# Attention outputs carried to the projection's layout by DMA instead of TensorE transposes

**Profiler page.** One profiled execution on the slowest core, in us unless ns is written; L12 is line 12 of the kernel. 1 busy time (PEld: TensorE's weight loads), 2 busy tenths in 40 slices (PEclk: granted clock), 3 DMA queues, 4 the chain that ended last, 5 costly groups with the idle time before them and its releaser, 6 DMA issues.

```text
span 437.7 us, 8612 instructions
## 1 busy us (share of the span) xinstructions
PE 415.2 (95%) x2572; PEld 128.0 (29%) x2572; DVE 353.4 (81%) x429; ACT 326.2 (75%) x675; POOL 43.1 (10%) x132
## 2 busy tenths in 40 slices
PE   6989899999999999999999999999999999999996
PEld 6641222222222222222222222222222233344442
DVE  5969999899999999999999999999999815344342
ACT  1463288898889898889889888889898889633332
POOL 3037301400000000001000000000000000000000
PEclk9999999999999999999999999999999999999999
DMA  5295350020002001100200020002000430032220
GB/s 158 58 264 143 101 189 0 5 57 14 21 3 54 21 14 34 34 18 0 54 14 18 0 54 14 19 11 57 18 1 2 170 121 24 26 96 77 70 68 24
DMA packets 25578, 23.28 MB, mean 53 GB/s; under 512 B 3778, under 2 KB 22724, under 8 KB 25428
## 3 DMA queue, kind: packets, MB, share of 16 engines
q1 hardware_dynamic: 25120, 22.81, 18.1%
q10 hardware_dynamic: 436, 0.20, 0.2%
HBM read 14.30 MB, written 7.36 MB: 49 GB/s over the span
## 4 chain that ended last, share of the span: by engine, by line
PE 62%; DVE 16%; issue 11%; ACT 8%; DMA 1%; ACTq 1%; DVEq 1%
PE ps L1094 22%; DVE negmax L864 13%; PE ps L1039 12%; PE ps L1062 10%; ACT probs L693 7%; PE ps L1122 6%; PE ps L1129 6%; DMA w_nat<-in_L_attn_w_v_dram 1%; PE ps L990 1%; PE ps L1114 1%; DVE o_rec L872 1%; PE ps L1106 1%; DVE xn L793 0%; PE ps L963 0%; PE ps L1173 0%
## 5 line engine op out<-in xcount | busy, mean ns | idle before, releaser
L864 DVE TENSOR_REDUCE negmax<-ps 128x1 f32<-128x1024 f32 x256 | 300.3, 1217 | 24.2 <-PE ps L1039 22.1
L693 ACT ACTIVATE probs<-ps 128x512 f32<-128x512 f32 x512 | 268.3, 604 | 33.4 <-PE ps L1062 32.1
L1062 PE MATMUL ps<-q_buf,k_buf 50*128 50x512 bf16 x512 | 159.8, 383 | 6.7 <-ACT probs L693 3.3
L1039 PE MATMUL ps<-k_buf,q_buf 48*128 48x512 bf16 x512 | 147.6, 381 | 7.0 <-DVE negmax L864 5.0
L1094 PE MATMUL ps<-probs,v_st 128*9 128x512 f32 x1024 | 133.9, 595 | 0.0
L1039 PEld LDWEIGHTS ps<-k_buf,q_buf 48*128 48x128 bf16 x512 | 35.8, 94 | 142.3 <-DVE negmax L864 96.1
L1062 PEld LDWEIGHTS ps<-q_buf,k_buf 50*128 50x128 bf16 x512 | 38.9, 93 | 62.3 <-ACT probs L693 51.4
L889 DVE TENSOR_TENSOR probs<-probs,gate_b 128x512 f32<-128x512 f32 x32 | 22.1, 693 | 34.5 <-ACT probs L671 34.5
L671 ACT ACTIVATE probs<-ps 128x512 f32<-128x512 f32 x32 | 19.1, 596 | 33.8 <-PE ps L1122 33.7
L1122 PE MATMUL ps<-h_t,w_sb 128*128 128x512 f32 x64 | 32.7, 596 | 0.2 <-ACT probs L693 0.2
L1129 PE MATMUL ps<-probs,w_sb 128*128 128x512 f32 x64 | 32.4, 592 | 0.0
(11 more groups left out here) (103 smaller groups left out, 176.9 us busy)
## 6 DMA issues: line engine op xcount, KB each, us to landing
w_sb<-in_L_ffn_w_dram SPq DMA_DIRECT2D x16, 256.0 KB, 2.8
q_buf<-q_rows SPq DMA_DIRECT2D x32, 96.0 KB, 2.1
k_buf<-k_rows SPq DMA_DIRECT2D x16, 192.0 KB, 3.3
gate_b<-gate_rows SPq DMA_DIRECT2D x1, 2048.0 KB, 7.2
q_rows<-split SPq DMA_DIRECT2D x3, 384.0 KB, 3.3
v_st<-v_all SPq DMA_DIRECT2D x8, 144.0 KB, 2.1
x_sb<-in_L_attn_x_dram SPq DMA_DIRECT2D x4, 256.0 KB, 5.0
q_buf<-mrow_sb SPq DMA_DIRECT2D x64, 2.0 KB
```

The source lines that it names most:

```text
L693: ac.activation(probs[:, kt % PRING, col_head(i, q, p), :], ps[:, ring_bank(i, q, "exp", p), :], ACT.Exp, scale=SCALE).then_inc(s["exp_don ...
L864: v.tensor_reduce(negmax[:, pair, par, t:t + 1], row_scores[m % 2].rearrange("p a k -> p (a k)"), AX.X, ALU.max, negate=True).then_inc(s[" ...
L1039: mm = pe.matmul(row_scores[m % 2][:, a, :], q_buf[buf][rows, pair, t * P:(t + 1) * P], k_buf[buf // 2][rows, pair, a * 512:(a + 1) * 512] ...
L1062: pe.matmul(ps[:, ring_bank(i, q, "exp", p), :], k_buf[buf // 2][rows, pair, kt * P:(kt + 1) * P], q_buf[buf][rows, pair, :], start=True, ...
```

**Timings so far.**

| what | value |
|---|---|
| time, median of 3 runs | 441.29 us (439.95 to 442.23) |
| the profiled execution | 439.67 us, span 437.7 us |
| busy: PE, DVE, ACT, POOL | 415.2, 353.4, 326.2, 43.1 us |
| granted TensorE clock | full (9 or more tenths in every slice) |
| turns of outputs on TensorE, first and last start | 84.4 and 380.1 us |
| last copy of the outputs' bank (L675) | 378.18 to 378.78 us |
| fourth gate product (L889) starts | 384.15 us |
| one group of the experts on TensorE, behind 385 us | 1.72 us |
| one issue of a small DMA on SyncE's queue (L379) | 611 ns |

**Task.**

```python
def reference(x, w_q, w_k, w_v, w_o, scores, expert_weights, expert_indices, w1, w2, bias, c, wmod):
    # x: 2 x 1024 x 128; 16 heads of 8; 8 experts, 128 -> 512 -> 128; 512 tokens' worth of expert indices
    mod = (silu(c) @ wmod).reshape(2, 6, 1, -1)
    sa, ca, ga, sb, cb, gb = (mod[:, n] for n in range(6))
    ga, gb = (sign(g) * maximum(abs(g), 0.25) for g in (ga, gb))
    h = layernorm(x) * (1 + ca) + sa
    q, k, v = (split_heads(h @ w.T) for w in (w_q, w_k, w_v))
    weights = softmax(einsum('bqhd,bkhd->bhqk', q, k) * 8 ** -0.5)
    x = x + ga * (einsum('bhqk,bkhd->bqhd', weights, v).reshape(2, 1024, 128) @ w_o.T)
    h = layernorm(x) * (1 + cb) + sb
    xs, tok = tokens_sorted_by_expert(h, expert_indices)          # the first 512 tokens, top 2 of 8
    ys = ragged_dot(gelu(ragged_dot(xs, w1, per_expert)), w2, per_expert) * expert_weights_sorted
    return x + gb * (zeros.at[tok].add(ys) + bias)
```

**Change tried.** TensorE's turns of the outputs and of the heads go, with ScalarE's, VectorE's and GpSimd's work on them. When a unit's bank has been copied to SBUF, SyncE's queue sends it to DRAM: for each of four heads one DMA with the 8 output rows and one with the sum's row, written 8 times. In the last pass two loads per chunk bring outputs and sums back with the 128 channels on the partitions. GpSimd divides chunks 0, 1 and 2 in place: an integer guess at the reciprocal, three Newton steps of three operations and a product, 11 operations of 128x512 per chunk, spread over the steps. VectorE inverts chunk 3's sums in four pieces between gate products and multiplies. Chunk 0 alone is projected before the second norm, chunk 1 seven steps into the tail, chunks 2 and 3 among the experts. The copy of a unit's bank waits until the sends of the unit before have landed. The ring keeps its order with one place skipped twice in 32 steps, the gates' load is issued at step 4 of the last pass instead of 11, and the stores of chunks 1 to 3 come behind the first reload of the expert weights.

```diff
--- before.py
+++ after.py
...
+        raw_rows = nc.dram_tensor("raw_rows", [HALVES, U // 2, QH * HD, CH], F32).ap()
+        sum_rows = nc.dram_tensor("sum_rows", [HALVES, U // 2, QH * HD, CH], F32).ap()
         x_sb = sb("x_sb", [P, NT, D])
...
+        rec = sb("rec", [P, CH])
+        rec_step = sb("rec_step", [P, CH])
+        two = sb("two", [P, 1])
...
+        HEADS_IN = {1: (0, 1), 2 * KT: (2,), 3 * KT: (3,)}
+        DIVIDE = {4: (0, 0, 1), 5: (0, 1, 3), 6: (0, 3, 4), KT: (0, 4, 6), KT + 1: (0, 6, 8), KT + 2: (0, 8, 10),
+                  KT + 3: (0, 10, 11), TAIL + 1: (1, 0, 11), 2 * KT + 1: (2, 0, 11)}
+        TAIL_PIECES = {TAIL + 1: ("proj", 0), TAIL + 5: ("norm", 0), TAIL + 7: ("proj", 1),
                        TAIL + 10: ("ff1", 0), TAIL + 12: ("expert", 0)}
...
+        SKIPS = (12, 28)
...
+            skips = [(q, "skip", 0)] if q % STEPS in SKIPS else []
+            return exps[:2] + maxima + skips + exps[2:]
...
+        def send_output(eng, u_next, half, g):
+            eng.wait_ge(s["acc_copied"], u_next)
+            for j in range(QH):
+                rows = slice(j * HD, (j + 1) * HD)
+                at = j * (P // QH)
+                eng.dma_start(raw_rows[half, g][rows, :], o_sb[at:at + HD, :]).then_inc(s["o_sent"], 16)
+                sums = o_sb[at + HD:at + VC, :].rearrange("p (o n) -> p o n", o=1).to_broadcast([1, HD, CH])
+                eng.dma_start(sum_rows[half, g][rows, :].rearrange("(o d) n -> o d n", o=1), sums).then_inc(s["o_summed"], 16)
+        def load_heads(eng, n):
+            b, half = n // HALVES, n % HALVES
+            groups = slice(b * (G // B), (b + 1) * (G // B))
+            eng.dma_start(heads_t[:, n, :], raw_rows[half, groups].rearrange("g r n -> (g r) n")).then_inc(hd_in[n], 16)
+            eng.dma_start(resid[:, n, :], sum_rows[half, groups].rearrange("g r n -> (g r) n")).then_inc(hd_in[n], 16)
...
             def step(i, q):
-                if type(i) is int and i > 0 and q == TAIL:
+                if type(i) is int and i > 0 and q == KT // 2:
                     sp.wait_ge(s["gate_spilled"], 16)
                     sp.dma_start(gate_b[:, :, :], gate_rows.rearrange("(o e) t -> o e t", o=1).to_broadcast([P, E, FT])).then_inc(s["gate_b_in"], 16)
+                if type(i) is int and i > 0 and q == TAIL + 1:
                     for n in range(2):
                         sp.dma_start(w1_sb[n][:, :], w1_v[:, n, :]).then_inc(s[f"w1_in{n}"], 16)
                         sp.dma_start(w2_sb[n][:, :, :], w2_v[:, n, :, :]).then_inc(s[f"w2_in{n}"], 16)
...
                 if start_of(i, q, LEAD_MB):
                     u, t, _ = stream(i, q, LEAD_MB)
                     send_max_rows(sp, u + 1, t, 1)
+                if start_of(i, q, LEAD_ACC):
+                    u, t, _ = stream(i, q, LEAD_ACC)
+                    send_output(sp, u + 1, t % 2, i * 2 + (q + LEAD_ACC) // KT // 2)
+                if type(i) is int and i > 0 and q in HEADS_IN:
+                    done = (i * STEPS + q + LEAD_ACC) // KT + 1
+                    sp.wait_ge(s["o_sent"], 16 * QH * done)
+                    sp.wait_ge(s["o_summed"], 16 * QH * done)
+                    for n in HEADS_IN[q]:
+                        load_heads(sp, n)
...
-            for n in range(1, NCH):
-                sp.wait_ge(s["x1_made"], n + 1)
-                sp.dma_start(out_rows[:, n * CT:(n + 1) * CT, :], res[:, n * CT:(n + 1) * CT, :]).then_inc(s["stored"], 16)
-            with sp.Fori(0, E // 2 - 1) as i:
+            def next_weights(i):
                 for n in range(2):
                     sp.wait_ge(s["ff1_mm"], (i * 2 + n + 1) * FB)
                     sp.dma_start(w1_sb[n][:, :], w1_v[:, i * 2 + n + 2, :]).then_inc(s[f"w1_in{n}"], 16)
                     sp.wait_ge(s["ff2_mm"], (i * 2 + n + 1) * FB)
                     sp.dma_start(w2_sb[n][:, :, :], w2_v[:, i * 2 + n + 2, :, :]).then_inc(s[f"w2_in{n}"], 16)
+            next_weights(0)
+            for n in range(1, NCH):
+                sp.wait_ge(s["x1_made"], n + 1)
+                sp.dma_start(out_rows[:, n * CT:(n + 1) * CT, :], res[:, n * CT:(n + 1) * CT, :]).then_inc(s["stored"], 16)
+            with sp.Fori(1, E // 2 - 1) as i:
+                next_weights(i)
             for n in range(2):
                 half = slice(n * CT // 2, (n + 1) * CT // 2)
                 sp.wait_ge(s["y_added"], n + 1)
...
                 pool.tensor_tensor(split[:, chunk, is_k, 2, :], resid[:, n % 4, :], split[:, chunk, is_k, 1, :],
                                    ALU.subtract).then_inc(s["part_low2"], 1)
...
+            def divide(n, a, b):
+                sums, bits = resid[:, n, :], rec[:, :].bitcast(I32)
+                for k in range(a, b):
+                    if n or k:
+                        pool.wait_ge(s["rec_ops"], n * 11 + k)
+                    if k == 0:
+                        pool.wait_ge(hd_in[n], 32)
+                        pool.tensor_scalar(bits, sums.bitcast(I32), -1, RECIP_BITS, ALU.mult, ALU.add).then_inc(s["rec_ops"], 1)
+                    elif k == 10:
+                        pool.tensor_tensor(heads_t[:, n, :], heads_t[:, n, :], rec[:, :], ALU.mult).then_inc(s["rec_ops"], 1)
+                    elif k % 3 == 1:
+                        pool.tensor_tensor(rec_step[:, :], sums, rec[:, :], ALU.mult).then_inc(s["rec_ops"], 1)
+                    elif k % 3 == 2:
+                        pool.wait_ge(s["two_made"], 1)
+                        pool.tensor_tensor(rec_step[:, :], two[:, 0:1].to_broadcast([P, CH]), rec_step[:, :], ALU.subtract).then_inc(s["rec_ops"], 1)
+                    else:
+                        pool.tensor_tensor(rec[:, :], rec[:, :], rec_step[:, :], ALU.mult).then_inc(s["rec_ops"], 1)
+            pool.memset(two[:, :], 2.0).then_inc(s["two_made"], 1)
             residual2(NP0)
             low2(NP0)
...
+                if type(i) is int and i > 0 and q in DIVIDE:
+                    divide(*DIVIDE[q])
...
             def copy_acc(u_next):
                 ac.wait_ge(s["value_mm"], PRING + KT * u_next)
+                if type(u_next) is not int or u_next > 1:
+                    ac.wait_ge(s["o_sent"], 16 * QH * (u_next - 1))
+                    ac.wait_ge(s["o_summed"], 16 * QH * (u_next - 1))
                 ac.activation(o_sb[:, :], acc, ACT.Copy).then_inc(s["acc_copied"], 1)
...
+            def last_reciprocal(t):
+                if t == 0:
+                    v.wait_ge(hd_in[NCH - 1], 32)
+                part = resid[:, NCH - 1, t * P:(t + 1) * P]
+                v.reciprocal(part, part).then_inc(s["rec_made"], 1)
+            def last_heads():
+                v.wait_ge(s["rec_made"], CT)
+                v.tensor_tensor(heads_t[:, NCH - 1, :], heads_t[:, NCH - 1, :], resid[:, NCH - 1, :], ALU.mult).then_inc(s["hd_made"], 1)
...
                 if piece == "proj":
                     add_projection(n)
+                if piece == "proj" and n == 0:
+                    second_norm()
                 if piece == "proj" and n == 1:
-                    second_norm()
-                if piece == "proj" and n == NCH - 2:
                     v.wait_ge(s["gate_b_in"], 16)
                     v.tensor_copy(credit[:, 2:3], ones[:, 0:1]).then_inc(s["gated"], FRING)
...
             gates(0, 3)
-            copy_heads(NCH - 1)
+            last_reciprocal(0)
             gates(0, 4)
+            last_reciprocal(1)
+            gates(0, 5)
+            add_projection(NCH - 2)
+            last_reciprocal(2)
+            gates(0, 6)
+            last_reciprocal(3)
+            gates(0, 7)
+            last_heads()
             add_projection(NCH - 1)
-            for n in range(5, 2 * FB):
-                gates(0, n)
             with v.Fori(1, E // 2) as i:
                 for n in range(2 * FB):
                     gates(i, n)
...
             def project_heads(n):
-                pe.wait_ge(s["hd_sb"], n + 1)
+                if n < NCH - 1:
+                    pe.wait_ge(s["rec_ops"], 11 * (n + 1))
+                else:
+                    pe.wait_ge(s["hd_made"], 1)
+                if n == 0:
+                    pe.wait_ge(s["max_done"], 2 + MT * U)
                 if n > 0:
                     pe.wait_ge(s["x1_made"], n)
                 for t in range(CT):
...
-            expert_step(0, 1, False)
-            pe.wait_ge(s["o_made"], U)
-            turn_heads(NCH - 1)
-            expert_step(0, 2, False)
+            pe.wait_ge(s["acc_copied"], U)
+            for n in range(1, 5):
+                expert_step(0, n, False)
+            project_heads(NCH - 2)
+            for n in range(5, 2 * FB):
+                expert_step(0, n, False)
             project_heads(NCH - 1)
-            for n in range(3, 2 * FB):
-                expert_step(0, n, False)
             with pe.Fori(1, E // 2 - 1) as i:
                 experts(i, False)
             experts(E // 2 - 1, True)
```

(66 more changed lines are left out.)

**Outcome.** New time over old: 0.9911, so faster.

The changed kernel takes 437.38 us (median of 6 runs, 436.42 to 437.82) against 441.62 us before (median of 6 runs, 438.62 to 442.23): a ratio of 0.9911, 95% interval 0.9887 to 0.9935. That is 4.2 us less, clear of the noise but under 2%, and not the 11 us that were forecast. The profiled execution's span is 435.0 us, 2.7 us under that of before.

A forecast was written before the change was run, and what follows sets the result against it. VectorE's row maxima and, in steps with extra work, TensorE were taken to set the loop's pace. 441.3 - 12.6 (loop) - 2 (behind the maxima) + 4 (last-chunk stall) = 430.7 us; predicted 430.5, range 426 to 435.

The forecast's parts named there:

- The gain in the loop: Up to the end of the row maxima: removing two turns for each of 14 units saves 28 x 0.45 = 12.6 us.
- two microseconds of gain in the tail: Behind the maxima: turns of heads and outputs and one projection leave full TensorE; ScalarE's nearly full exponentials limit it to 2 us.
- whether its operations would finish in time: GpSimd's 11 operations per chunk, at most 1.6 us each, fit between loads and projections, the second chunk barely.
- its way to a slower kernel: First chunk: each GpSimd operation holds VectorE's maxima up, 11 x 1.6 = 17.6 us, ending at 448; slower given 0.03.
- a stall of 4 us at the last chunk: Fifth gate product: VectorE's first reciprocal waits for the last unit's outputs, stalling TensorE some 4 us, reciprocal included.
- the transfers at 9 to 10 us behind the last copy: Last unit's outputs through DRAM: eight DMA issues 3 to 5 us, two landings 5 us, about 9 to 10 us.

**Why the prediction was wrong: the loop gave what was forecast, the tail and the last chunk took most of it back.**

The forecast was 430.5 us, with a range from 426 to 435; the kernel took 437.38, against 441.62 before. The main cause of the small gain: the loop is 13.1 us shorter by the profile, but GpSimd's Newton operations on chunk 1 (the second of the four chunks of 512 tokens), run beside VectorE's second norm, lengthened the tail (from the last row maxima to the last copy of the outputs' bank) by 4.6 us over what it takes without them, and the last chunk's trip through DRAM left TensorE idle for 4.1 us and then at half clock, which cost 6.8 of the 7.6 us by which the rest of the kernel grew.

**The gain in the loop was right.** It was put at 28 turns of 0.45 us, 12.6 us, allowed by VectorE's idle time. Measured: the row maxima end 13.1 us sooner, a step with a turn went from 2.86 us to 2.38, and VectorE's idle time in front of its maxima from 24.2 us to 13.3. The 0.48 us by which the steps of the kernel before differ, and which the forecast read but did not use, would give 13.4.

**The step that failed first: two microseconds of gain in the tail.** The forecast took that from the turns and the projection that leave the tail, and what it counted there is real. With nine of GpSimd's eleven operations on chunk 1 left out, the tail took 25.95 us against 27.77 before the change, 1.82 us less. In the kernel as changed it took 30.51. The forecast had looked at GpSimd only for whether its operations would finish in time (they did, at 0.62 to 1.29 us each on this chunk), and had named a hold on VectorE only for the row maxima, as its way to a slower kernel. The maxima were not held: 16 of them beside chunk 0's division took 1219 ns on the mean, as elsewhere. The norm's chain of small operations was: six of its operations took 0.89 to 1.13 us instead of 0.16 or 0.17, each ending 0.02 or 0.03 us behind the GpSimd operation beside it, and the norm went from 4.2 us to 9.7. TensorE's queue had the norm's transposes next, so its 2.72 us wait, and a value group of 1.90 us instead of 1.05 behind it (granted clock 0.50), went straight into the time. With the nine operations left out the kernel took 431.67 us, the norm 4.3 us, and TensorE did not wait for it.

The Trainium skill has this in "SBUF — State Buffer", section "SBUF: two separate sides": of a GpSimd operation and a VectorE operation that has two SBUF inputs or runs in a 2-port mode, whichever starts first has the shared port pair for the whole instruction, and the other waits. The trace agrees: what was held works from SBUF to SBUF, while the maxima, which read PSUM, and the added projection, which reads one of its two inputs there (0.69 us beside GpSimd's work, as before), were not. The norm's statistics, which have one SBUF input, were not held either (four in 0.87 us for 0.86).

**The step that was undersized: a stall of 4 us at the last chunk.** The wait itself was right: the forecast put the transfers at 9 to 10 us behind the last copy and the stall at 4; the sums came back after 9.7 us and TensorE waited 4.08. What it left out is the price of an idle TensorE. Behind the wait the granted clock was 0.51, its lower level, for 5.2 us, and the down product, the projection and the up product took 5.18 us. With four unneeded matmuls put into the wait the clock stayed at full level and the same three took 2.69: 2.5 us for the clock alone. With the last chunk loaded early, so that no transfer is waited for (it then held another chunk's data), wait and slow stretch both went and the kernel took 430.06 us. Of the 7.6 us lost in the end, 6.8 came back there. The remaining 0.8 is a wait of 0.52 us for a gate product behind the last chunk's projection and 0.29 us of work: the projection of chunk 2, which the forecast counted as gone from the tail, runs here, in place of the last chunk's turns.

**The sum.** Forecast -12.6 - 2 + 4 = -10.6 us. By the profiles -13.08 + 2.74 + 7.64 = -2.70; by the medians -4.2, since the profiled execution of before lay 2 us under its median and that of the changed kernel 0.6 under its own. With both causes taken away at once the kernel took 426.79 us, 10.6 us under the change and 14.8 under the kernel before.

**What to carry to other kernels.**

Work moved to an idle GpSimd is not free because it ends in time: ask what VectorE does from SBUF to SBUF in the same microseconds, above all a chain of tiny dependent operations, each of which can wait for a whole long one (0.16 us became up to 1.13). Work off the critical path in a loop may lie on it in the last pass, where nothing is left to overlap a trip through DRAM: take the last pass's trip from the issues, the landings and the first consumer in queue order. And when a wait of TensorE is forecast, add the slower clock behind it, read from a stretch of the same kernel; here a 4.1 us wait cost 6.6 us, and a wait of 4.0 us in the kernel with the Newton operations left out cost 5.5, as the clock came back sooner there, for a reason that no run shows.

**What the runs showed of the hardware that was not expected.**

- The hold works in both directions. Beside VectorE's gate products, GpSimd's last three operations on chunk 2 took 1.59 or 1.60 us instead of 1.04 to 1.27, and three of the gate products 1.07, 1.11 and 1.47 instead of 0.69.
- Operations that GpSimd did not hold up: maxima read from PSUM (1.22 us), a sum of a PSUM and an SBUF operand (0.69), and the norm's statistics (four in 0.87).
- A send of one row written eight times cost SyncE's queue 0.69 us to issue (median of 64), the send of eight rows 0.31; the eight issues of the last unit took 4.6 us of its 9.7 us trip.
